# Rolling the middle chunks of a mixture-of-experts feed-forward into hardware loops on TensorE, ScalarE and VectorE

### What is the reference?

```python
def ffn(x, Wr, W1, W2):                      # flat: 4096 x 128
    weights, ids = top_k(flat @ Wr.T, 2); weights = softmax(weights)
    h = einsum('nc,efc->nef', flat, W1)      # 8 experts, 512 rows each
    val, gate = h[..., :256], h[..., 256:]
    act = val * silu(gate)
    expert_outputs = einsum('nef,ecf->nec', act, W2)
    return einsum('nec,ne->nc', expert_outputs, router_weights)
x = x + 0.5 * ffn(layernorm(x))
x = x + attention(layernorm(x))              # rotary, softmax over 1024 keys
x = x + 0.5 * ffn(layernorm(x))
```

### What was edited?

On TensorE, ScalarE and VectorE the Python loop over the two middle pairs of chunks becomes a hardware loop (Fori) of two trips, in both feed-forward stages. Inside it the round r is a register, so that the wait counts and the addresses into X and V that depend on it are computed by register instructions at run time; the arithmetic and its order are the same.

```diff
@@ ScalarE, ffn
                 chunk(0, 0, back=False, weights=with_qkv)
                 chunk(1, 1)
-                for r in range(1, NCH // CPB - 1):
+                with sc.Fori(1, NCH // CPB - 1) as r:
                     for u in range(CPB):
                         chunk(CPB * r + u, u)
                 chunk(NCH - 2, 0)
@@ TensorE, ffn
                 chunk(1, 1)
-                for r in range(1, NCH // CPB - 1):
+                with pe.Fori(1, NCH // CPB - 1) as r:
                     for u in range(CPB):
                         chunk(CPB * r + u, u)
                 chunk(NCH - 2, 0)
@@ VectorE, ffn
                 ffn_chunk(p0, 0, 1)
-                for r in range(1, rounds - 1):
+                with dve.Fori(1, rounds - 1) as r:
                     for u in range(CPB):
                         ffn_chunk(p0, r, u)
                 ffn_chunk(p0, rounds - 1, 0, ahead=False)
```

### What does the profiler show before the change?

How to read it: one execution, slowest core, us unless ns; L and a number is a source line. 1 busy time by engine, 2 the same in 40 slices (tenths; PEclk the granted TensorE clock), 3 DMA queues, 4 the chain that set the end, 5 groups by cost and what they waited for, 6 DMA issues and landing times.

```text
span 1255.3 us, 31378 instructions
## 1 busy us (share of the span) xinstructions
PE 1230.6 (98%) x10208; PEld 609.7 (49%) x10208; DVE 1109.6 (88%) x2256; ACT 802.1 (64%) x1546; POOL 149.0 (12%) x454
## 2 busy tenths in 40 slices
PE   6999999999899999999999999999999999999998
PEld 4776666676422222222222222222225777777776
DVE  7889888898789999999999999999995777787775
ACT  5533333333259999999999999999996333333332
POOL 0021222210241111111111111111110000000000
PEclk9999999999869999999999999999999999999999
DMA  7000111002102111111111111111111000000000
GB/s 214 1 26 28 49 51 49 26 29 70 51 21 80 34 42 32 38 36 32 42 32 42 32 32 42 32 42 32 36 47 42 16 18 28 28 28 27 10 9 9
DMA packets 54202, 48.43 MB, mean 39 GB/s; under 512 B 11632, under 2 KB 46960, under 8 KB 54128
## 3 DMA queue, kind: packets, MB, share of 16 engines
q1 hardware_dynamic: 54128, 47.48, 12.4%
HBM read 23.73 MB, written 23.33 MB: 37 GB/s over the span
## 4 chain that ended last, share of the span: by engine, by line
PE 96%; DVE 2%; ACT 1%; issue 0%; DMA 0%; DVEq 0%; ACTq 0%
PE ps L859 26%; PE ps L1014 23%; PE ps L999 22%; PE ps L846 18%; PE ps L814 1%; PE ps L836 1%; PE ps L781 1%; PE ps L966 1%; PE ps L823 1%; PE ps L853 1%; DVE mx L1262 1%; PE ps L873 0%; DVE X L1208 0%; ACT probs L750 0%; DMA X<-x_in 0%
## 5 line engine op out<-in xcount | busy, mean ns | idle before, releaser
L1262 DVE TENSOR_REDUCE mx<-ps 128x1 f32<-128x1024 f32 x512 | 586.0, 1216 | 9.3 <-PE ps L873 4.0
L750 ACT ACTIVATE probs<-ps 128x512 f32<-128x512 f32 x1024 | 551.2, 600 | 32.2 <-PE ps L999 27.7
L669 ACT ACTIVATE sg<-ps,unscale 128x512 f32<-128x512 f32 x256 | 173.6, 687 | 273.9 <-PE ps L859 273.5
L1014 PE MATMUL ps<-probs,vh 128*32 128x256 f32 x4096 | 328.2, 392 | 0.0
L999 PE MATMUL ps<-Q,K 51*128 51x512 bf16 x1024 | 321.6, 384 | 1.8 <-ACT probs L750 0.4
L966 PE MATMUL ps<-K,Q 48*128 48x512 bf16 x1008 | 319.5, 388 | 1.2 <-DVE mx L1262 0.6
L846 PEld LDWEIGHTS ps<-w,act 128*128 128x128 f32 x2048 | 247.9, 192 | 17.8 <-issue 0.8
L846 PE MATMUL ps<-w,act 128*128 128x128 f32 x2048 | 249.3, 275 | 0.0
L1196 DVE SCALAR_TENSOR_TENSOR act<-ps,unscale,sg 128x512 f32<-128x512 f32 x256 | 183.3, 746 | 42.7 <-PE ps L859 17.4
L859 PE MATMUL ps<-x_hi,w_hi 128*128 128x512 f16 x512 | 194.8, 381 | 1.7 <-DVE w_lo L1154 1.0
L859 PE MATMUL ps<-x_lo,w_hi 128*128 128x512 f16 x512 | 194.6, 380 | 0.0
(11 more groups left out here) (89 smaller groups left out, 605.2 us busy)
## 6 DMA issues: line engine op xcount, KB each, us to landing
o_parts<-ot SPq DMA_DIRECT2D x64, 128.0 KB, 1.9
q_stack<-parts SPq DMA_DIRECT2D x96, 64.0 KB, 2.0
k_stack<-parts SPq DMA_DIRECT2D x96, 64.0 KB, 2.0
Q<-q_stack SPq DMA_DIRECT2D x64, 96.0 KB, 2.3
K<-k_stack SPq DMA_DIRECT2D x64, 96.0 KB, 2.3
probs<-w_in SPq DMA_DIRECT2D x8, 256.0 KB, 5.1
att<-o_parts SPq DMA_DIRECT2D x16, 128.0 KB, 2.6
rden<-rdens SPq DMA_DIRECT2D x16, 128.0 KB, 2.6
```

The lines of the kernel that those rows point to most:

```text
L669: nc.scalar.activation(sg[:, j, :], hid[2 * j], ACT.Silu, scale=unscale[:, e, 2 + j:3 + j]).then_inc(silu_done, 1)
L750: nc.scalar.activation(probs[:, kb % PSLOTS, j * CH:(j + 1) * CH], score[u][i], ACT.Exp, scale=SCALE).then_inc(probs_ready, 1)
L1014: last = nc.tensor.matmul(opsum[u][VW * c:VW * (c + 1), :], vh[:, u % 2, kb, :], probs[:, kb % PSLOTS, c * QW:(c + 1) * QW], start=(kb == ...
L1262: nc.vector.tensor_reduce(mx[:, u % 2, t:t + 1], pair.rearrange("p a b -> p (a b)"), AX_X, ALU.max).then_inc(max_read, 1)
```

### What were the times without the change?

| | |
|---|---|
| time, median of 3 runs | 1257.09 us (1256.59 to 1259.28) |
| the profiled execution's own time | 1257.09 us |
| its span, instructions | 1255.3 us, 31378 |
| TensorE matmul busy | 1230.6 us (98%) |
| VectorE busy | 1109.6 us (88%) |
| ScalarE busy | 802.1 us (64%) |
| GpSimd busy | 149.0 us (12%) |
| chain that ended last | PE 96%, DVE 2%, ACT 1% |

### What did the forecast say?

The prediction took TensorE, busy throughout, to bound both feed-forward stages. It added 3.5 us for VectorE's register addresses and 0.8 us for back edges, about 4 us, giving 1261 us, range 1254 to 1279.

### Faster or slower?

The edit cost 0.75% of the run time.

The changed kernel takes 1266.89 us (median of 7 runs, 1264.35 to 1272.24), the kernel before 1257.07 us (7 runs); the ratio is 1.0075, with a 95% interval of 1.0062 to 1.0088. Between the two medians it is slower by 9.8 us; the ratio is worth 9.4 us.

A forecast was written before the change was run, and what follows sets the result against it.

The forecast's parts named there:

- TensorE is full in both feed-forward stages, so its shorter stream gives nothing.: Both feed-forward stages: TensorE is busy for all 35 us of 35 us windows, so fewer instructions give nothing back.
- the prediction's case for much slower: Eight looped chunks: TensorE's sequencer falls behind on register arithmetic, 0.1 us on some 60 waits each, 48 us; given little chance.
- The back edge costs at most 0.4 us for each of two loops, 0.8 us in all.: Feed-forward loops: the back edge, once per loop on each of three engines, costs up to 0.4 us per loop.
- 50 addresses from a register at 0.12 us each, less what VectorE has free, cost about 3.5 us in the first stage.: First feed-forward, VectorE: 6 us at most per chunk against 4.2 us free; up to 7 us over four chunks, about half counted.
- VectorE's 4.2 us free per chunk: First feed-forward: VectorE's free time per chunk of about 36 us, set against the cost of register addresses.
- those 6 us: First feed-forward, VectorE: 50 operations per chunk with an address into X, 0.12 us more each, 6 us at most.
- In the second feed-forward the register arithmetic costs nothing.: Second feed-forward, VectorE: 41 x 0.12 = 4.9 us go into 8 us of free time, costing nothing.
- The low clock behind the first feed-forward: Behind the first feed-forward TensorE drops to clock 0.50; shifted timing might avoid that, giving about 7 us back, 1250 us.

### Why was the prediction right in direction and wrong in its sum?

Forecast was a loss of about 4 us, 1261 us; measured were 1266.89 us against 1257.07, inside the stated range of 1254 to 1279. The rest, about 3.4 us, is what VectorE's registers delay (2.9 us in the first feed-forward) and a gap of 2.31 us in written-out code near the end, which neither kernel has without that instruction.

- **TensorE is full in both feed-forward stages, so its shorter stream gives nothing.** Held. With only TensorE and ScalarE looped the kernel took 0.9998 times the time before. The same run answers the prediction's case for much slower, a TensorE sequencer that falls behind in register arithmetic: it does not.
- **The back edge costs at most 0.4 us for each of two loops, 0.8 us in all.** This is the step that failed, by a factor of seven. VectorE stood still for 3.37 and 3.34 us at its two back edges, and TensorE, which never waited for VectorE's product before, lost 1.96 and 2.09 us at once and 1.7 us of clock behind the second. With the back edges announced by that hint, the two stages got 2.7 and 2.9 us back. The prediction gave no row for its 0.4 us. The one loop of VectorE in the kernel before, in the attention stage, couldn't have shown the cost: its body has 67 instructions, and 13 back edges leave no mark, while the feed-forward bodies have 393 and 348. With the attention body lengthened to about 460 instructions the same loop showed a gap of 1.99 us at its one back edge and a ratio of 1.0023, and the same extra instruction removed the gap (ratio 1.0005).
- **50 addresses from a register at 0.12 us each, less what VectorE has free, cost about 3.5 us in the first stage.** The size came out near, 2.9 us with the back edge announced, but by luck: the mechanism was another. Four accumulations into X, with addresses from registers, take 1.11 to 1.13 us, as with constants (1.12): those 32 addresses of a chunk don't show. What shows is 0.2 us ahead of the gated product, twice in a chunk of the first stage, behind chains of short operations (0.42 to 0.63 us and 0.20 to 0.42 us). My reading, not tested, is that register instructions hide behind a long operation and not behind a short one. TensorE's products come 0.6 to 0.8 us later for it in each of four looped chunks.
- **VectorE's 4.2 us free per chunk absorb 4.2 of those 6 us before anything is lost.** Wrong as an argument, and a little as a number: 4.2 us are free in a window of 35 us, and a chunk of this stage takes 39.4 us, so it has about 4.7. But that is a mean; at the expert where moments and the inverse root stand ahead of the product there is none, and a delay of 0.45 us reached TensorE at once.
- **In the second feed-forward the register arithmetic costs nothing.** Held as far as the trace goes: with the back edge announced, a looped chunk takes 37.13 us as before, and TensorE's only wait for the product there, 0.9 us, follows the 2.31 us gap behind the loop and not a register.
- **The low clock behind the first feed-forward could give 7 us back.** It did not: the attention stage took 0.3 us more. The clock came in elsewhere: after 2.09 us without work in the second feed-forward it was granted at 0.64 and 0.51 for about 4 us, 1.7 us more. With VectorE alone looped, the same wait of 2.1 us left the clock at 1.00, and that stage lost 2.3 us in place of 4.0.

### What carries over to other kernels?

Before a written-out stretch becomes a hardware loop, count the instructions of the body on each engine, with those for registers and semaphores: here bodies of about 350 to 460 on VectorE cost 2 to 3.4 us at each back edge and one of 67 cost nothing, so the price can't be read from a short loop next door. Where a long body must stay, announce the back edge with a branch prefetch hint at its head; it took the gap away both times it was tried. Then look behind the loop: each of the three announced loops was followed by a new gap of 1.1 to 2.3 us in written-out code, and one of the three reached TensorE (0.9 us). And judge slack at the operation that the full engine waits for next, not by the mean over a window.

### What did the runs show of the hardware?

- A gap at a back edge may be put down to "issue" or to another engine's operation that happened to end near it (GpSimd's, 0.2 us earlier). "issue" alone is no sign of it: in most chunks of the first feed-forward, in the kernel before too, VectorE has an "issue" gap of 1.5 us ahead of one of its gated products. The signs to look for are the place, between the last and the first operation of a loop body, and two packets of an instruction queue 2.4 to 2.7 us apart, the first within 1 us of the gap's start and the second 0.2 to 0.4 us behind its end. That held at the three back edges at which VectorE stood still (178, 1112 and 639 us); only in two of them did the first packet lie in the gap.
- TensorE's bodies of 421 and 403 instructions and ScalarE's of 130 and 110 took their back edges without a mark, in the same two loops in which VectorE's 393 and 348 cost 3.37 and 3.34 us. I did not test where TensorE's or ScalarE's limit lies.
- Gaps of 1.96 and 2.09 us in TensorE's work, of nearly equal length, left the clock at 1.00 in one place and dropped it to 0.51 in the other; and the 2.1 us gap with VectorE alone looped, at the same point of the program, left it at 1.00. The loss of such a gap is so its length, or its length and 1.7 us more.
